# Reordering the software-pipelined turns of a fused audio tower: five row-tiled groups on TensorE where there were six, and one more turn of lag

**Profile.** One profiled execution on the slowest core, in us unless ns is written; L12 is line 12 of the kernel. 1 busy time (PEld: TensorE's weight loads), 2 busy tenths in 40 slices (PEclk: granted clock), 3 DMA queues, 4 the chain that ended last, 5 costly groups with the idle time before them and its releaser, 6 DMA issues.

```text
span 1379.1 us, 28946 instructions
## 1 busy us (share of the span) xinstructions
PE 1326.5 (96%) x11692; PEld 624.8 (45%) x11692; DVE 1081.9 (78%) x2428; ACT 875.9 (64%) x1192; POOL 415.9 (30%) x795
## 2 busy tenths in 40 slices
PE   5689999999999999999999999999999999999996
PEld 4334444444444444444444444444444444444432
DVE  5367888888888888888888888888888888888653
ACT  3346676766667676666667666666766666665653
POOL 3222323233323323332332333233233323321113
PEclk9789999999999999999999999999999999999998
DMA  3000000000000000000000000000000000000000
GB/s 88 9 9 10 9 2 13 14 13 14 14 9 6 13 14 13 14 13 7 8 14 13 13 14 14 4 11 14 14 13 14 14 2 13 14 9 6 6 9 8
DMA packets 40750, 17.67 MB, mean 13 GB/s; under 512 B 34726, under 2 KB 40102, under 8 KB 40552
## 3 DMA queue, kind: packets, MB, share of 16 engines
q1 hardware_dynamic: 39928, 14.74, 4.3%
q10 hardware_dynamic: 688, 1.07, 0.4%
HBM read 10.72 MB, written 4.06 MB: 11 GB/s over the span
## 4 chain that ended last, share of the span: by engine, by line
PE 92%; DVE 4%; ACT 2%; DMA 1%; issue 1%; POOL 0%; ACTq 0%; SPq 0%; POOLq 0%; DVEq 0%
PE psum L858 16%; PE psum L918 16%; PE psum L868 16%; PE psum L929 15%; PE psum L834 5%; PE psum L951 4%; PE psum L891 4%; PE psum L879 4%; PE psum L963 3%; PE psum L1035 2%; PE psum L1017 1%; PE psum L941 1%; DVE mx L621 1%; PE psum L828 1%; ACT hid L351 1%; PE psum L905 1%
## 5 line engine op out<-in xcount | busy, mean ns | idle before, releaser
L621 DVE TENSOR_REDUCE mx<-psum 128x4 f32<-128x992 f32 x256 | 297.5, 1184 | 115.7 <-PE psum L891 115.7
L332 POOL TENSOR_TENSOR tanh<-kq 128x28 f32<-128x28 f32 (+8 forms) x283 | 134.5, 475 | 563.8 <-PE psum L963 552.9
L364 ACT ACTIVATE prob<-psum 124x992 f32<-124x992 f32 x256 | 250.8, 1006 | 59.0 <-PE psum L868 58.0
L868 PE MATMUL psum<-g,nst 64*124 64x496 f32 x1024 | 260.9, 598 | 4.4 <-DMA g<-mneg 2.8
L351 ACT ACTIVATE hid<-psum 128x992 f32<-128x992 f32 x256 | 244.3, 995 | 25.4 <-PE psum L858 21.9
L858 PE MATMUL psum<-n2st,w 64*128 64x496 f32 x1024 | 250.8, 599 | 1.5 <-ACT n2st L394 0.9
L929 PE MATMUL psum<-prob,nn 124*64 124x496 f32 x1024 | 232.4, 585 | 0.7 <-ACT prob L364 0.7
L918 PE MATMUL psum<-hid,w 128*64 128x496 f32 x1024 | 232.2, 585 | 0.0
L315 POOL TENSOR_TENSOR yw<-yw 124x512 f32<-124x512 f32 x64 | 81.6, 1276 | 380.5 <-DVE yw L610 380.5
L358 ACT ACTIVATE yt<-psum,b 128x496 f32<-128x496 f32 x128 | 86.4, 675 | 127.5 <-PE psum L918 127.5
L370 ACT ACTIVATE ut<-psum 128x496 f32<-128x496 f32 x128 | 74.8, 585 | 139.8 <-PE psum L929 135.9
(11 more groups left out here) (116 smaller groups left out, 1600.8 us busy)
## 6 DMA issues: line engine op xcount, KB each, us to landing
xt<-in_xT SPq DMA_DIRECT2D x32, 128.0 KB, 2.8
xin<-in_x SPq DMA_DIRECT2D x32, 128.0 KB, 2.9
out<-res SPq DMA_DIRECT2D x32, 124.0 KB
const<-in_const SPq DMA_DIRECT2D x1, 524.0 KB, 5.8
hid<-in_W1T ACTq DMA_DIRECT2D x1, 512.0 KB, 7.5
w<-in_W2T SPq DMA_DIRECT2D x1, 512.0 KB
g<-mneg SPq DMA_DIRECT2D x32, 15.5 KB
den<-ut SPq DMA_DIRECT2D x32, 15.5 KB
```

What stands on the lines that cost most here:

```text
L332: last = nc.gpsimd.tensor_tensor(t[:, :, 0:r + 1], q[:, :, 0:r + 1], k[:, 0:rows, r:r + 1].broadcast_to([128, rows, r + 1]), ALU.add)
L364: nc.scalar.activation(prob[0:HALF, prob_slot(p, i), :].rearrange("p (k n) -> p k n", k=2), banks_of(f"s{i}")[0:HALF, :, 0:PAIR], ACT.Exp) ...
L621: V.tensor_reduce(to[:, :, 2 * four:2 * four + 2, b], banks_of(f"mx{i}")[:, :, 0:PAIR].rearrange("p r (k s) -> p r k s", k=2), AX.X, ALU.m ...
L868: last = mm(banks_of(f"s{i}")[0:HALF, par, 0:PAIR], nst[rows, p % 2, b, tt, 0:HALF], g[rows, p % 2, 2 * four:2 * four + 2, b * TOKENS:(b + ...
```

**Starting point.**

| what | value |
|---|---|
| median of three runs | 1381.42 us |
| profiled execution: time, span | 1380.93 us, 1379.1 us |
| TensorE matmuls busy | 1326.5 us (96%), x11692 |
| VectorE busy | 1081.9 us (78%) |
| ScalarE busy | 875.9 us (64%) |
| GpSimd busy | 415.9 us (30%) |
| chain that ended last: TensorE, VectorE | 92%, 4% |
| a turn in the middle (keys_queries at 700.02 us, then at 740.35 us) | 40.33 us |

**Reference program.**

```python
score  = einsum('nwsu,u->nws', tanh(qry[:, :, None, :] + key + b), v)   # windows of 9
h      = einsum('nwsc,nws->nwc', x_win, softmax(score, axis=2))
n      = layernorm(h)
q,k,val = n @ WQ, n @ WK, n @ WV                                          # 8 heads of 64
h      = h + (softmax(q k^T / sqrt(8)) val) @ Wout + bout
n2     = layernorm(h)
gate   = n2 @ Wg^T + bg;  combine = softmax over the top 2 of 8
out    = h + sum_e combine[e] * (relu(n2 @ W1[e]^T + b1[e]) @ W2[e]^T + b2[e])
```

**Change tried.** The order of the steps, their lags and their banks are replaced on all engines. `inverses`, and with it projection, second norm, and experts, comes a turn later, and TURNS grows from PAIRS + 6 to PAIRS + 8. Because `ht` is then read a turn later, it gets a fourth slot. The set-up of the expert weights, one piece before, is done in two halves at two places. The row-tiled steps of a turn stand in five groups, of 5, 7, 3, 3 and 16 steps.

```diff
 PE_STEPS = [
-    ("l2_0", 5, 3, 1), ("rp", 2, 4, 1), ("l1_6", 5, 5, 2), ("l1_5", 5, 2, 2), ("l1_3", 5, 0, 2), ("s0", 3, 4, 2),
-    ("gate", 5, 6, 2), ("agg", 2, 2, 1), ("rb1", 4, 0, 2), ("rb0", 4, 4, 2), ("kq", 0, 6, 2), ("s2", 3, 2, 2),
-    ("s1", 3, 0, 2), ("hn", 2, 4, 2), ("s3", 3, 6, 2), ("l1_2", 5, 2, 2), ("op", 4, 5, 1), ("av0", 3, 1, 1),
-    ("av1", 3, 4, 1), ("h2n", 4, 0, 2), ("nst", 2, 2, 2), ("l1_7", 5, 6, 2), ("l1_4", 5, 0, 2), ("s4", 3, 4, 2),
-    ("g1", 2, 2, 2), ("g0", 2, 6, 2), ("s7", 3, 0, 2), ("mx7", 2, 2, 2), ("sc", 1, 4, 1), ("s5", 3, 6, 2),
-    ("mx6", 2, 0, 2), ("mx1", 2, 4, 2), ("scn", 1, 3, 1), ("l2_1", 5, 2, 1), ("av2", 3, 6, 1), ("l2_3", 5, 5, 1),
-    ("l2_2", 5, 3, 1), ("mx0", 2, 0, 2), ("n2st", 4, 6, 2), ("s6", 3, 4, 2), ("mx5", 2, 2, 2), ("l1_1", 4, 6, 2),
-    ("mx4", 2, 0, 2), ("et", 1, 4, 1), ("l1_0", 4, 2, 2), ("mx3", 2, 6, 2), ("mx2", 2, 0, 2), ("av3", 3, 5, 1),
-    ("yn1", 5, 6, 2), ("yn0", 5, 0, 2), ("mt", 2, 2, 1)]
+    ("mt", 3, 4, 1), ("l2_0", 6, 5, 1), ("rp", 2, 2, 1), ("av3", 4, 4, 1), ("rb0", 5, 6, 2), ("agg", 2, 1, 1),
+    ("rb1", 5, 4, 2), ("kq", 0, 2, 2), ("s1", 3, 6, 2), ("s0", 3, 0, 2), ("hn", 2, 4, 2), ("s3", 3, 2, 2),
+    ("s2", 3, 6, 2), ("av0", 3, 1, 1), ("op", 5, 4, 1), ("av1", 3, 6, 1), ("h2n", 5, 2, 2), ("nst", 2, 4, 2),
+    ("l1_4", 6, 0, 2), ("s4", 3, 2, 2), ("l1_7", 6, 4, 2), ("g0", 2, 0, 2), ("g1", 2, 6, 2), ("sc", 1, 5, 1),
+    ("mx1", 2, 3, 2), ("s5", 3, 0, 2), ("mx6", 2, 6, 2), ("l2_1", 6, 2, 1), ("scn", 1, 3, 1), ("mx7", 2, 0, 2),
+    ("s7", 3, 4, 2), ("mx5", 2, 6, 2), ("av2", 3, 3, 1), ("l2_3", 6, 5, 1), ("l2_2", 6, 3, 1), ("n2st", 5, 0, 2),
+    ("mx0", 2, 6, 2), ("s6", 3, 4, 2), ("mx4", 2, 0, 2), ("et", 1, 2, 1), ("l1_1", 5, 6, 2), ("mx2", 2, 4, 2),
+    ("l1_0", 5, 0, 2), ("yn1", 6, 2, 2), ("l1_2", 5, 6, 2), ("yn0", 6, 4, 2), ("mx3", 2, 0, 2), ("l1_5", 5, 2, 2),
+    ("l1_3", 5, 6, 2), ("gate", 5, 0, 2), ("l1_6", 5, 2, 2)]
-TURNS = PAIRS + 6
+TURNS = PAIRS + 8
-        ht = sb("ht", [128, 3, TOKENS])
+        ht = sb("ht", [128, 4, TOKENS])
 # VectorE, the end of a turn and the start of the next:
-                stage(turn, 0, window_weights)
-                stage(turn, 4, weigh, 1)
-                stage(turn, 4, weigh, 0)
-                stage(turn, 0, band_weights)
-                stage(turn, 2, invert)
-                # next turn: gate_scores, window_out, normalise 1, normalise 0, centre1, ...
+                stage(turn, 0, window_weights)
+                stage(turn, 1, row_max, 2)
+                stage(turn, 5, weigh, 1)
+                stage(turn, 1, row_max, 3)
+                stage(turn, 5, weigh, 0)
+                stage(turn, 3, invert)
+                stage(turn, 4, gate_scores)
+                # next turn: band_weights, normalise 0, window_out, normalise 1, centre1, ...
```

More of the change, by code:

```diff
@@ L45 @@
 PLACE = {step: n for n, (step, _, _, _) in enumerate(PE_STEPS)}
-TURNS = PAIRS + 6
+TURNS = PAIRS + 8
 MAP_BANKS = [b for b in range(8) if b - BANK["kq"] not in (0, 1)][:2]
 PRODUCT_BANKS = [b for b in range(8) if b - BANK["kq"] not in (0, 1) and b - BANK["hn"] not in (0, 1)][:4]
-EXPERT_BANKS = list(dict.fromkeys(BANK[f"mx{i}"] + k for i in range(HEADS) for k in range(2)))[:3]
+STEPS = [step for step, _, _, _ in PE_STEPS]
+SOON = (STEPS + STEPS)[STEPS.index("mt"):][:4]
+EXPERT_BANKS = [[b for b in range(8) if b not in [BANK[step] + k for step in steps for k in range(2)]]
+                for steps in (("scn", "et"), SOON)]
+EXPERT_BANKS = [(free + [b for b in range(8) if b not in free])[:3] for free in EXPERT_BANKS]
 def bank_users():
@@ L72, in bank_users @@
                     use("products", 0, PRODUCT_BANKS)
-                if p == 0 and step == "mt":
-                    use("experts", 0, EXPERT_BANKS)
+                if p == 0 and step in ("scn", "mt"):
+                    c = ("scn", "mt").index(step)
+                    use(f"experts{c}", 0, EXPERT_BANKS[c])
     return before
@@ L164, in audio_tower @@
         psum = ctx.enter_context(nc.psum_tensor("psum", [128, 8, 512], F32))
-        filled = {step: sem(f"filled_{step}") for step in (*BANK, "maps", "products", "experts")}
-        drained = {step: sem(f"drained_{step}") for step in (*BANK, "maps", "products", "experts")}
+        filled = {step: sem(f"filled_{step}") for step in (*BANK, "maps", "products", "experts0", "experts1")}
+        drained = {step: sem(f"drained_{step}") for step in (*BANK, "maps", "products", "experts0", "experts1")}
         before = bank_users()
@@ L295, in _ @@
                 stage(turn, 0, load_columns)
[L296 to L299, removed]
+                stage(turn, 5, denominators)
+                stage(turn, 8, store)
+                stage(turn, 2, load_rows)
+                stage(turn, 3, maxima)
             for n in range(2):
@@ L341, in _ @@
             for turn in range(TURNS):
-                stage(turn, 6, expert_sum, 1)
-                stage(turn, 6, expert_sum, 0)
+                stage(turn, 7, expert_sum, 1)
                 stage(turn, 0, query_plus_key)
+                stage(turn, 7, expert_sum, 0)
         @block.scalar
@@ L429, in maxima, with set_up_experts @@
                                      ).then_inc(drained["mt"], 1)
[L431 to L439, removed]
+            def set_up_experts(c):
+                until_filled(act, f"experts{c}", 0)
+                rows, banks = slice(64 * c, 64 * c + C - 1), EXPERT_BANKS[c]
+                nc.scalar.activation(g_w[rows, :], psum[rows, banks[2], 0:EXPERTS], ACT.Copy)
+                for k in range(2):
+                    last = nc.scalar.activation(w1[rows, 4 * k:4 * k + 4, :].rearrange("p e n -> p (e n)"),
+                                                psum[rows, banks[k], :], ACT.Copy)
+                last.then_inc(drained[f"experts{c}"], 1)
             act.dma_start(tok[:, :], io["tok"]).then_inc(tok_loaded, 16)
@@ L450, in _ @@
             for turn in range(TURNS):
[L451 to L454, removed]
+                stage(turn, 6, relu, 3)
+                stage(turn, 6, relu, 6)
                 stage(turn, 3, maxima)
                 if turn == 3:
-                    set_up_experts()
-                stage(turn, 5, expert_out, 0)
-                stage(turn, 5, relu, 6)
-                stage(turn, 5, relu, 5)
@@ L461, in _ @@
[L461 to L484, removed]
@@ L485, in _ @@
-                stage(turn, 4, norm2_cols)
-                stage(turn, 3, scores_exp, 6)
+                    set_up_experts(1)
+                stage(turn, 1, window_tanh)
+                stage(turn, 6, expert_out, 0)
+                stage(turn, 4, attn_sums, 3)
+                stage(turn, 0, keys_queries)
+                stage(turn, 3, scores_exp, 1)
+                stage(turn, 3, scores_exp, 0)
+                stage(turn, 3, scores_exp, 3)
+                stage(turn, 3, scores_exp, 2)
@@ new lines, in _ @@
+                stage(turn, 6, gate_exp)
+                stage(turn, 3, attn_sums, 0)
+                stage(turn, 3, attn_sums, 1)
+                stage(turn, 5, h2_rows)
+                stage(turn, 2, norm1_cols)
+                stage(turn, 6, relu, 4)
+                stage(turn, 3, scores_exp, 4)
+                stage(turn, 6, relu, 7)
+                stage(turn, 2, gram_out, 0)
+                stage(turn, 2, gram_out, 1)
+                stage(turn, 3, scores_exp, 5)
+                stage(turn, 1, window_exp)
@@ new lines, in _ @@
+                if turn == 1:
+                    set_up_experts(0)
+                stage(turn, 3, scores_exp, 7)
+                stage(turn, 3, attn_sums, 2)
+                stage(turn, 6, expert_out, 3)
+                stage(turn, 6, expert_out, 1)
+                stage(turn, 5, norm2_cols)
+                stage(turn, 6, expert_out, 2)
+                stage(turn, 3, scores_exp, 6)
+                stage(turn, 5, relu, 1)
+                stage(turn, 5, relu, 0)
+                stage(turn, 5, relu, 2)
@@ L669, in window_out @@
             def window_out(p):
-                until_drained(dve, "op", p - 3)
+                until_drained(dve, "op", p - 4)
                 until_filled(dve, "agg", p)
-                V.tensor_copy(ht[:, p % 3, :], bank_of("agg")[:, 0:TOKENS]).then_inc(drained["agg"], 1)
+                V.tensor_copy(ht[:, p % 4, :], bank_of("agg")[:, 0:TOKENS]).then_inc(drained["agg"], 1)
             def centre1(p):
@@ L690, in residual @@
                 until_filled(dve, "op", p)
-                V.scalar_tensor_tensor(h2t[:, :], bank_of("op")[:, 0:TOKENS], o_bias[:, 0:1], ht[:, p % 3, :],
+                V.scalar_tensor_tensor(h2t[:, :], bank_of("op")[:, 0:TOKENS], o_bias[:, 0:1], ht[:, p % 4, :],
                                        ALU.add, ALU.add).then_inc(drained["op"], 1)
@@ L746, in _ @@
             for turn in range(TURNS):
-                stage(turn, 4, gate_scores)
+                stage(turn, 1, band_weights)
+                stage(turn, 4, normalise, 0)
```

(105 more changed lines are left out.)

**Outcome.** New time over old: 1.0659, so slower.

The changed kernel takes 1473.03 us (median; 1471.63 to 1473.39) against 1381.54 us before: a ratio of 1.0659 (95% interval 1.064 to 1.0679). It is 91 us slower, far outside the range forecast.

What follows compares the result with a forecast made beforehand. The prediction took TensorE to bound the kernel, its matmuls busy for 96% of the span. From 1381 us it took 8 for the saved group and added 4 for the thin turns: about 1377 us, range 1364 to 1394.

Steps and rivals of the forecast that it cites:

- one row-tiled group fewer: On TensorE, one change from column to row tiles and back removed per turn: 0.22 to 0.3 us saved, 7 to 9 us in 32 turns.
- the way back: TensorE's change from row tiles back to column tiles, assumed to cost as much as the 0.11 us change or a little more.
- the thin turns at the start and end: One extra partly filled turn at either end from the added lag, each some 20 to 25 us, costing 3 to 6 us together.
- the tighter waits: Less work between spreading step and window sum, and an earlier first attention sum: to fit within about 0.1 us a turn, some 2 us.
- The sum 1381 - 8 + 4: Time before, less the steady saving, plus the thin turns, with the odd stall gained or lost: about 1377 us.
- the strongest way to a slower kernel: VectorE half a microsecond late to the band weights each turn, window sum waits: 16 us added, near 1393 us; slower by over 0.5%: 0.23.

**Why the prediction was wrong.**

**The main cause.** The slowdown is the new place of the gate's ranks on VectorE (`gate_ranks`, five operations that find each token's top 2 experts), where they run against GpSimd. With the ranks alone put back behind the residual, the changed kernel took 1381.96 us instead of 1473.03 (ratio to the kernel before 1.0006, 0.9997 to 1.0015). With the ranks left late but eight of GpSimd's nine window sums left out, it took 1378.42 us. Neither the longest row-tiled group, of sixteen steps, nor the extra turn of lag costs the 91 us, since both runs have them.

**How 2 us of work became 91 us.** TensorE's `mx` steps fill PSUM banks that VectorE's `row_max` steps reduce to row maxima, and layer 1 reuses the banks of `mx0`. From the end of `row_max` 5 to the start of `row_max` 0, VectorE needs about 4.1 us with the ranks late and GpSimd's sums left out (737.87 to 741.98), 4.5 us with GpSimd's sums and the ranks put back (701.70 to 706.23), and 6.95 us with both, in the changed kernel (745.51 to 752.46). TensorE has `mx0` filled some 4.5 us into that stretch: in all three its step starts 4.11 us in, and where VectorE waits for it the reduction starts 0.43 us later (742.41). So either load just fits, and the two together are about 2.4 us late. TensorE then idles about 0.8 and 1.38 us in a turn, and in most turns it works for a few microseconds more at half its clock.

Against the run with the ranks put back, the changed kernel's span is 90.2 us longer (1470.4 against 1380.2): matmul busy time rose by 34.0 us (1358.3 against 1324.3), the matmuls at the lower clock, and time without a matmul by the other 56.2 us, nearly all of it the two waits (35.9 and 23.0 us, which were 0.9 and 2.9 with the ranks put back). The turns tell the two apart. With the ranks put back a middle turn, from one `keys_queries` to the next, took 40.13 us. In the changed kernel the five middle turns that had both gaps but kept the clock at 1.00 took 42.46 or 42.47 us, and those in which it fell 43.94 to 44.19 us. So the waits alone cost 2.3 us a turn, and a fall of the clock some 1.6 us more: in 20 turns 32 us, an estimate that agrees with the 34.0 us of busy time. The mean of 25 middle turns (159.44 to 1249.37), of which 19 had the lower clock, was 43.60 us.

The Trainium skill, "SBUF — State Buffer", section "Who interferes with whom", says that a VectorE instruction with two inputs in SBUF contends with a GpSimd instruction that reads SBUF, and that issue order decides who blocks. The traces agree that the two contend: the compare took 2.77 us where it began amid GpSimd's additions and 0.41 us where GpSimd was done, while the row maxima, which read PSUM alone, kept their 1.18 us. They do not bear out the order: in the kernel before with the ranks late, GpSimd's addition started first by the rows (720.82 against 720.89) and yet was the one that grew, from 0.43 to 0.77 us.

**Step by step.**

- That one row-tiled group fewer saves 0.22 to 0.3 us a turn: the size was close. (The five groups hold 6, 7, 3, 3 and 16 steps; the first was given as 5.) With the ranks put back, 25 middle turns took 40.13 us each (158.41 to 1161.62) against 40.34 before (175.76 to 1184.24): 0.21 us a turn, 5.3 us in those 25 turns. The rows before fit the mechanism: a score took 0.11 us more right behind a column-tiled step, and for the way back, which the prediction guessed, a row-maximum step took 0.22 us inside a group (726.46 to 726.68) and 0.32 us as the last one ahead of a column-tiled step (715.10 to 715.42). No run took out a group alone.
- That the thin turns at the start and end cost 3 to 6 us: slightly too low. In that same run the last `keys_queries` started 22.6 us earlier than before (1161.62 against 1184.24), but from there to the end took 218.6 us against 194.9. Start and end together cost 6.4 us in these two profiled runs, which takes back the whole steady gain. So the order of TensorE as such is worth nothing here: 1382 us against 1381.
- That the tighter waits fit within 0.1 us a turn: this is the step that failed; the waits, with the clock that fell behind them, cost 3.47 us a turn (43.60 against 40.13). The sum 1381 - 8 + 4 even left the term out, and 0.1 us in 32 turns is 3.2 us, not the 2 us named. The prediction looked for VectorE's danger at the inversion, the band weights and the window sum, and priced the inversion at the 3.46 us it took before. The inversion fell to 2.5 us, as GpSimd was no longer beside it, and in the changed kernel's trace the window sum waited for the band weights twice, 1.8 us in all. It never asked what else had moved on VectorE, nor whom a moved step would now run beside.
- That the strongest way to a slower kernel was VectorE coming half a microsecond late to the band weights, 1393 us: the right engine, but it was late by 2.4 us instead of half a microsecond, at another step, and the clock fell with it, which the prediction did not reckon with.

What stays open: why the clock stayed up in five of the 25 turns with the same two gaps, and what decides whether VectorE or GpSimd is held up where the two meet.

**What to carry to other kernels.**

When a schedule is reordered, redo the ledger of each engine that drains PSUM, from the last thing it did in time to the moment its next result is needed, and use durations for the neighbours that the new place has, not the old one. Two loads that each fit such a gap can be far too much together. A tensor_tensor on VectorE with both inputs in SBUF belongs where GpSimd is idle, and best into a wait that exists anyway.

**What the runs showed of the hardware that was not expected.**

- A VectorE operation with two inputs in SBUF was held up for longer than one GpSimd instruction: in the changed kernel the compare that began at 745.51 ended 0.2 us behind GpSimd's first pause (748.00 to 748.08), with the end of four additions in between, and in all 25 turns with both gaps it took 2.69 to 2.77 us. With the ranks put back, the softmax weights of 63x72 elements, beside the same additions, took 2.01 us at the median; in the changed kernel, where GpSimd was done by then, they took 0.23 us. In the kernel before with the ranks late, the compare mostly lost nothing (0.41 us in 19 of 27 turns) and a GpSimd addition lost 0.34 us.
- Two gaps of about 0.8 and 1.38 us, shortly one behind the other, were followed by a lower clock in 20 of the 25 turns that had both: in the turn shown the granted clock was 0.50 from 754 to 757 us and 1.00 again by 758. "TensorE: Matmul & The Clock Gate" of the Trainium skill, Part 1, tells of a gate that throttles after idleness and is opened by activity, at half and at full rate; the trace agrees on the two rates (0.50 and 1.00). 34.0 of the 90.2 us were such stretched matmuls.
